# Transposing attention weights in the scores' banks by products with the identity, with another order of work on VectorE

## The edit

The transposes go from four full-array transposes of 128x128 into `pt_ps` to sixteen products of 49x49 with the identity, each on a quarter of the array, into the banks of the scores. They therefore wait for the subtraction of the octet whose scores were made in the same step, and later scores wait for the copy of the transposes. On VectorE the subtraction stands right behind the maximum, the sum is followed by the reciprocal and then by the second residual, and the two chunks of statistics stand behind the subtraction and behind the second residual. (`pt_ps` is renamed `tp_ps` and serves the set-up only.)

```diff
@@ def step (vector)
                 if there(k + SCORE_LEAD, last):
                     maximum(g, k + SCORE_LEAD)
                     next(between, None)
-                if stat is not None:
-                    take_stats(*stat[:3], stat[3])
-                    next(between, None)
                 if there(k + SCORE_LEAD, last):
                     below_maximum(g, k + SCORE_LEAD)
                     next(between, None)
                 if stat is not None:
-                    take_stats(*stat[:3], stat[4])
+                    take_stats(*stat[:3], stat[3])
                     next(between, None)
                 if there(k + OUTPUT_LEAD, last):
                     residual(g, k + OUTPUT_LEAD, 0)
...
                 if there(k + SCORE_LEAD, last):
                     total(g, k + SCORE_LEAD)
                     next(between, None)
+                if there(k + SCORE_LEAD, last):
+                    inverse(g, k + SCORE_LEAD)
+                    next(between, None)
                 if there(k + OUTPUT_LEAD, last):
                     residual(g, k + OUTPUT_LEAD, 1)
                     next(between, None)
-                if there(k + SCORE_LEAD, last):
-                    inverse(g, k + SCORE_LEAD)
+                if stat is not None:
+                    take_stats(*stat[:3], stat[4])
+                    next(between, None)
@@ def copy_probs (scalar)
-                nc.scalar.activation(pt[n % 2][:, :, :],
-                                     pt_ps[:, :].rearrange("p (b t) -> p b t", t=PAD)[:, :, 0:TOK],
+                nc.scalar.activation(pt[n % 2][:, :, :].rearrange("p (d c) t -> p c d t", c=2),
+                                     sc_ps[:, :, :].rearrange("p c (d t) -> p c d t", t=P)[:, :, :, 0:TOK],
                                      ACT.Copy).then_inc(pt_copied, 1)
@@ def transposes (tensor)
-            def transposes(g, n):
+            def transposes(g, n, end):
                 pe.wait_ge(norm_done, RING * g + n + 1)
-                if n > 0:
+
+                pe.wait_ge(sub_done, RING * g + min(n + SCORE_LEAD - TURN_LEAD + 1, end))
+                if n + SCORE_LEAD - TURN_LEAD >= end:
+
                     pe.wait_ge(pt_copied, RING * g + n)
+                pe.nop(nofuse=True)
                 for d in range(HALF):
-                    last = nc.tensor.transpose(pt_ps[:, d * P:(d + 1) * P],
-                                               pnorm[n % 2][:, 2 * d:2 * d + 2, :].rearrange("p a t -> p (a t)"),
-                                               id_sb[:, :])
+                    h, e = d // 2, d % 2
+                    for a in range(2):
+                        for c in range(2):
+                            rows = slice(PAD * c, PAD * c + TOK)
+                            last = nc.tensor.matmul(sc_ps[PAD * a:PAD * a + TOK, c, P * d:P * d + TOK],
+                                                    pnorm[n % 2][rows, 4 * h + 2 * e + a, 0:TOK], id_sb[rows, rows],
+                                                    start=True, stop=True)
                 last.then_inc(pt_done, 1)
@@ def scores (tensor)
                 if n > 0:
                     pe.wait_ge(sub_done, RING * g + n)
+                if n > SCORE_LEAD - TURN_LEAD:
+
+                    pe.wait_ge(pt_copied, RING * g + n - (SCORE_LEAD - TURN_LEAD))
                 pe.nop(nofuse=True)
```

More of the change, by code:

```diff
@@ L136, in build @@
         sc_ps = ps("sc_ps", [P, 2, 512])
-        pt_ps = ps("pt_ps", [P, 512])
+        tp_ps = ps("tp_ps", [P, 512])
         v_ps = ps("v_ps", [P, 512])
@@ L500, in _ @@
             dve.wait_ge(tops_turned, 1)
-            link(nc.vector.tensor_reduce(top[:, :], pt_ps[0:3, 0:P], AX.X, ALU.max))
+            link(nc.vector.tensor_reduce(top[:, :], tp_ps[0:3, 0:P], AX.X, ALU.max))
             link(nc.vector.tensor_scalar(top[:, :], top[:, :], 1.0 / AMAX_RANGE, AMAX_RANGE, ALU.max, ALU.min))
@@ L785, in step @@
                 if there(k + TURN_LEAD, end):
-                    transposes(g, k + TURN_LEAD)
+                    transposes(g, k + TURN_LEAD, end)
             pe.wait_ge(w_loaded, 16 * 10)
@@ L794, in _ @@
             pe.wait_ge(tops_ready, 1)
-            nc.tensor.transpose(pt_ps[0:3, 0:P], tops[:, :], id_sb[:, :]).then_inc(tops_turned, 1)
+            nc.tensor.transpose(tp_ps[0:3, 0:P], tops[:, :], id_sb[:, :]).then_inc(tops_turned, 1)
             pe.wait_ge(powers_ready, 1)
```

## The program it belongs to

```python
Q, K, V = conv1x1(gn(x), wq), conv1x1(gn(x), wk), conv1x1(gn(x), wv)
Qw, Kw, Vw = to_win(Q), to_win(K), to_win(V)           # (B*32*32, 49, 64)
attn = softmax(einsum('nqc,nkc->nqk', Qw, Kw) * 64 ** -0.5)
ow = einsum('nqk,nkc->nqc', attn, Vw)
y = conv1x1(from_win(ow), wo)
out = x + y * inv + (bn_beta - bn_mean * inv)          # inv = bn_gamma / sqrt(bn_var + 1e-5)
```

## Where the time went without the edit

| | |
|---|---|
| time, median of 3 (lowest to highest) | 2342.38 us (2341.56 to 2343.14) |
| profiled execution: time, span | 2342.14 us, 2340.3 us |
| mean granted TensorE clock | 0.989 |
| busy share PE / DVE / ACT / POOL | 94% / 85% / 81% / 71% |
| chain that ended last, by engine | PE 84%, issue 8%, POOL 4%, DVE 3% |
| VectorE, mean of one: maximum L397, subtraction L404 | 0.565, 0.549 us |
| sum L410, reciprocal L416 | 0.560, 0.192 us |
| residual L427, statistics L365 | 0.613, 0.558 us |
| idle of DVE before the maximum, per step | 0.35 us, ended by the scores |
| independent VectorE instructions in a row overlap by | about 0.08 us |
| end of the exponential to start of the sum | 0.04 us |

### Its profile

How to read it: one execution, slowest core, us unless ns; L and a number is a source line. 1 busy time by engine, 2 the same in 40 slices (tenths; PEclk the granted TensorE clock), 3 DMA queues, 4 the chain that set the end, 5 groups by cost and what they waited for, 6 DMA issues and landing times.

```text
span 2340.3 us, 172213 instructions
## 1 busy us (share of the span) xinstructions
PE 2192.8 (94%) x73735; PEld 1744.1 (75%) x73735; DVE 1977.9 (85%) x4342; ACT 1886.7 (81%) x3077; POOL 1661.7 (71%) x1546
## 2 busy tenths in 40 slices
PE   0399999999999999999999999999999999999998
PEld 0278777777778777777877887778877788777886
DVE  8878898888988889888898888888888888877666
ACT  0388878888788887788878888888878888788886
POOL 1367777777677776677767777777767777777775
PEclk9999999999999999999999999999999999999999
DMA  9657777677677776677767777677777777455552
GB/s 346 263 210 285 284 267 278 260 288 288 254 282 275 284 285 260 257 289 288 284 252 282 285 283 286 260 262 285 283 268 278 270 284 285 179 193 192 192 191 111
DMA packets 110782, 611.30 MB, mean 261 GB/s; under 512 B 13088, under 2 KB 13408, under 8 KB 110688
## 3 DMA queue, kind: packets, MB, share of 16 engines
q1 hardware_dynamic: 110688, 610.42, 69.7%
HBM read 404.85 MB, written 205.52 MB: 261 GB/s over the span
## 4 chain that ended last, share of the span: by engine, by line
PE 84%; issue 8%; POOL 4%; DVE 3%; ACT 1%; SPq 0%; DVEq 0%; POOLq 0%; ACTq 0%; DMA 0%
PE qk_ps L679 23%; PE v_ps L679 15%; PE y_ps L765 13%; PE pt_ps L687 12%; PE qk_ps L749 11%; PE sc_ps L731 10%; POOL xl L279 2%; DVE moments L376 1%; POOL xh L285 1%; POOL pnorm L292 0%; DVE stats L474 0%; ACT qk L597 0%; ACT prob L601 0%; DVE os L427 0%; ACT ot L624 0%
## 5 line engine op out<-in xcount | busy, mean ns | idle before, releaser
L292 POOL TENSOR_TENSOR pnorm<-prob,rinv 128x392 f32<-128x392 f32 x512 | 432.2, 844 | 588.7 <-DVE rinv L416 588.7
L279 POOL TENSOR_TENSOR xl<-xn,xh 128x784 f16<-128x784 f32 x512 | 835.8, 1632 | 0.6
L427 DVE SCALAR_TENSOR_TENSOR os<-y_ps,bias,xs 128x392 f32<-128x392 f32 x1024 | 628.5, 614 | 12.4 <-PE y_ps L765 9.7
L365 DVE BATCH_NORM_STATS2 stats<-st 128x392 f32 (+1 forms) x992 | 543.5, 557 | 4.0 <-DMA st<-x_dram 3.7
L588 ACT ACTIVATE xn<-xs,gn 128x784 f32<-128x784 f32 x428 | 466.6, 1091 | 63.1 <-issue 63.1
L624 ACT ACTIVATE ot<-qk_ps 128x392 f32<-128x392 f32 x512 | 271.0, 529 | 289.9 <-PE qk_ps L749 289.9
L285 POOL CAST xh<-xn 128x784 f16<-128x784 f32 x512 | 438.9, 857 | 78.8 <-ACT xn L588 78.8
L397 DVE TENSOR_REDUCE smax<-sc_ps 128x8 f32<-128x392 f32 x512 | 289.1, 565 | 207.6 <-PE sc_ps L731 193.8
L765 PE MATMUL y_ps<-ot,woT 64*64 64x196 f32 x8192 | 461.6, 334 | 2.6 <-DVE os L427 1.8
L597 ACT ACTIVATE qk<-qk_ps 128x784 f32<-128x784 f32 x512 | 421.5, 823 | 34.1 <-PE qk_ps L679 19.2
L679 PE MATMUL v_ps<-w_hi,xl 128*64 128x64 f16 x8192 | 444.2, 196 | 0.0
(11 more groups left out here) (78 smaller groups left out, 3150.2 us busy)
## 6 DMA issues: line engine op xcount, KB each, us to landing
xs<-x_dram SPq DMA_DIRECT2D x256, 784.0 KB, 5.4
out_dram<-os SPq DMA_DIRECT2D x256, 784.0 KB, 3.7
st<-x_dram SPq DMA_DIRECT2D x248, 784.0 KB, 6.7
id_sb<-ident_dram SPq DMA_DIRECT2D x1, 64.0 KB, 4.0
wo_sb<-wo_dram SPq DMA_DIRECT2D x2, 32.0 KB, 3.5
wq_sb<-wq_dram SPq DMA_DIRECT2D x1, 32.0 KB, 5.4
wk_sb<-wk_dram SPq DMA_DIRECT2D x1, 32.0 KB, 5.0
wv_sb<-wv_dram SPq DMA_DIRECT2D x1, 32.0 KB, 4.5
```

What stands on the lines that cost most here:

```text
L279: nc.gpsimd.tensor_tensor(slots(xl[j], w), windows(xn[j], w), slots(xh[j], w), ALU.subtract).then_inc(xl_ready, 1)
L292: nc.gpsimd.tensor_tensor(pnorm[n % 2][:, :, 0:TOK], prob[n % 2][:, :, :], rinv[n % 2][:, :].unsqueeze(2).to_broadcast([P, PAIRS, TOK]), A ...
L365: ins = nc.vector.bn_stats(stats[:, strip, c, :], st[slot][:, c * QCOL:(c + 1) * QCOL])
L427: nc.vector.scalar_tensor_tensor(po, y_ps[h][:, 0:QCOL].rearrange("p (i c) -> p i c", i=WIN), bias[:, :], px, ALU.add, ALU.add).then_inc(y ...
```

## Expected

TensorE, busy 94% at 4.21 us a step, was to wait for VectorE, with a two-step loop at 4.33 us per step. 2342 plus 48, 2 (last image) and 7 (image boundaries) gave about 2399 us, range 2360 to 2440.

## On the chip

Run time went up by 5.0%.

The changed kernel takes 2458.54 us, median of 4 runs (2454.02 to 2460.08), against 2341.97 us of the kernel before on the same chip: ratio 1.0497, 95% interval 1.0484 to 1.0510. It is about 117 us slower; forecast were 57 us, in a range that ended at 2440 us.

The account below looks back on a forecast made before the run.

Parts of the forecast that it names:

- TensorE's new wait for VectorE's subtraction: Between output products and transposes: transposes start about 1.23 us after the maximum starts, not 1.08, costing 0.15 us a step.
- the image boundaries: At seven boundaries TensorE can no longer run transposes and projections under a 3.58 us aggregation: about 1 us each, +7 us.
- direct chain: In the last image, without statistics, the direct loop sets the step at about 4.25 us, +2 us.
- the last image: Steps without statistics, set by the direct loop at about 4.25 us: +2 us in all.
- the one over two steps: Attention product through sum, next maximum and transposes to attention product: 8.66 us, 4.33 per step, +48 us over about 400 steps.
- The gain from the shorter transposes: Sixteen products on array quarters take 0.53 us instead of 0.59 for four transposes: 0.06 to 0.1 us less per step.
- The way in which the time could have ended below 2342 us: Statistics and subtraction stay hidden, only shorter transposes count, 512 times 0.06 us: about 2312 us; chance of faster 0.14.

## Looking back

### Why the prediction was wrong: right about the wait, no term for the loop's turn

The prediction said slower, by 57 us, from two causes: TensorE's new wait for VectorE's subtraction (50 us) and the image boundaries (7 us). It is slower by 117 us (4.97%): 64 us are the longer steps (the wait, less what the shorter transposes save), 41 us the turn of TensorE's loop and 11 us the first 13 steps. The step that failed is that these last two stand in the sum at nothing.

- **The main cause was named rightly.** TensorE now has to wait for VectorE's subtraction between the output products and the transposes, because the transposes write the banks of the scores. The stretch from output products to transposes grew from 0.818 to 1.02 us. With the maximum shortened by 0.3 us and nothing else changed, 83 of the 117 us came back (2375.69 us); with VectorE's old order, in which the subtraction ends later, the kernel took 2595.49 us (one run). Before, the transposes started 1.73 us after the scores. Now the maximum starts 0.65 us after the scores, the subtraction ends 1.17 us later, and 0.10 us after that the transposes can start: 1.92 us, 0.19 more.
- **The new order on VectorE** cannot be the cause by itself: put alone into the kernel before, it gave 2335.16 against 2343.74 us. In the changed kernel it is what keeps the loss small: with the old order there, 2595.49 us.
- **The length of an ordinary step was right, the direct chain mis-sized.** The prediction had two loops. One goes over two steps, from an attention product through ScalarE's exponential and VectorE's sum to the next maximum, and gives 4.33 us a step with statistics. The other is the direct chain scores, maximum, subtraction, transposes, projection, next scores: 4.25 us. Measured are 4.33 to 4.35 us with statistics, and 4.33 us in the last image without them. So the direct chain takes 4.33 us, not 4.25: from the maximum to the transposes it is 1.27 us where 1.23 was put, since the signal from the subtraction to the first product takes 0.10 us and not 0.05; the prediction doesn't say from what the rest of its 4.25 was added up. The two loops are nearly equal. That the one over two steps exists is seen where the maximum is short: steps of 4.20 us, with the maximum standing right behind a chunk of statistics, 1.72 us after the sum began, the figure of the prediction. The terms measured there, 2.88, 1.71, 0.95 and 2.85 us, make 8.39 us for two steps.
- **The steps were undercounted.** The prediction put 0.12 us on about 400 steps and 2 us on the last image, 50 us in all. The whole is 0.125 us on all 511, 64 us: the last image loses nearly as much per step as the others (0.11 us). That this is close to the 57 us of the forecast is in part luck, as the 7 us put on the image boundaries, which didn't come, fill half of the gap.
- **The gain from the shorter transposes came, but not all of it from them.** 0.06 to 0.1 us a step were expected; from the first transposing product to the projection it is 0.513 us instead of 0.586, 0.07 us less. With the long transposes under the new wait this stretch is 0.557 us, so only 0.044 us come from the quarter products.
- **The missing term is the turn of TensorE's loop, 41 us.** The loop of four steps turned right behind the transposes, and at that place the four long transposes of before hid the turn (0.586 us to the projection, as elsewhere). Behind 32 short product records the next projection comes 0.33 us late, 126 times. Three comparisons show that it is the short products that bare it. With long transposes under the same wait the turn costs 0.12 us; with the maximum shortened and the short products kept it costs 0.31 us, and 0.43 us in the last image of that run, where the transposes don't wait for the subtraction at all; with the turn put behind the long projection, and the order of work unchanged, the gap is gone everywhere and the kernel takes 2426.29 us, inside the forecast range of 2360 to 2440. So the short products alone bare the turn; the late wait alone, in front of long transposes, bares 0.12 us of it. That the cause inside the engine is the feed of instructions is likely, but no row shows it.
- **Image boundaries** were to add 7 us. They add nothing: about 10 us each before and after.
- **The first 13 steps** cost 11 us more, once, and had no term. With the long transposes under the same wait they cost no more than before (9.2 us over the median step, against 10.0 before and 21.4 in the changed kernel), so the short products bring this too. TensorE runs its code for the first time there, and packets of instructions come until 163 us and not until 151; that this is the cause is likely and not shown.

The way in which the time could have ended below 2342 us, the subtraction hidden and only the shorter transposes left, would have asked for a subtraction that ends 0.2 us earlier, and for a turn and first steps that cost no more than before.

### What to carry to other kernels

Before two users are put into one PSUM bank, add up what the second must now wait for, from the start of the first to its reader's last signal, and compare it with the work that the engine has in between; 0.07 us won by a faster operation are nothing against a chain that is 0.2 us longer. Count the loops over two steps as well. And look at what stands at the place where an engine's loop turns: long instructions there are cover, and an exchange for many short ones can cost more at the turn than it saves in four steps; then move the turn behind longer work.

### What the runs showed of the hardware

- In this kernel a turn of TensorE's loop costs nothing between transposes and projection behind four long transposes that need no late wait, and nothing between projection and values behind a projection of 1.05 us; in both, the attention products of the step after it start 0.03 us later. Behind 32 short records of 0.5 us in all it costs 0.33 us, and 0.43 us where these had no wait of their own.
- Doubling the body of TensorE's loop, from four steps to eight, took the kernel from 2458.54 to 3680.75 us. TensorE's matmul and weight-load instructions are 344 a step by the profile (two times 88071, over 512 steps): 1376 in four steps, 2752 in eight. The instruction queue moved 769 packets instead of 16, and 12.60 MB instead of 0.26, about 12 packets of 16 KiB in each of 63 turns, and 51% of the chain is "issue". In the changed kernel the 16 packets come in the first 163 us and the last 15 us, and none between. By the Trainium skill, "Runtime: NRT & Kernel Launch", section "Instruction fetch mechanics", TensorE's instruction memory holds 128 KiB, 2048 instructions, and is filled in blocks of 16 KiB. The runs agree with that: 1376 stay below it and are loaded once, 2752 are above it and are loaded at each turn, in packets of 16 KiB. The same section says that the cost of crossing a block is mostly hidden; here it was not: 1222 us for about 750 blocks, by estimate 1.6 us each, with the fall of the mean granted clock from 0.986 to 0.866 in it.
- A VectorE instruction that waits for its predecessor's result starts about 0.11 us later than one that does not: the subtraction starts 0.58 us after a maximum of 0.55 us, 0.03 us behind its end, while independent instructions in a row start 0.08 us before the end of the one ahead of them.
